# Third tiles of the last two experts of a mixture of experts multiplied and scattered apart

**Profiler page.** The page is one execution under the profiler, slowest core; times in us unless marked ns, Lnnn a source line. Parts: engine busy times, 40 slices in busy tenths (PEclk is TensorE's granted clock), DMA queues, the critical chain, the costliest instruction groups (busy, mean ns, idle before and its releaser), DMA issues. The chain is left out here.

```text
span 1698.9 us, 24413 instructions
## 1 busy us (share of the span) xinstructions
PE 1534.0 (90%) x8304; PEld 1018.9 (60%) x8304; DVE 1069.2 (63%) x2656; ACT 839.8 (49%) x1341; POOL 531.8 (31%) x348
## 2 busy tenths in 40 slices
PE   7899999979999997779956799899879999999996
PEld 4566666565644444479954555555554666677774
DVE  5699999754887867636656888888764451222221
ACT  3688888734566672312206777777632222111110
POOL 0112110004000000401113999999513226132323
PEclk9999999989999999889988999999989999999999
DMA  7443432006443314467736879898332002244441
GB/s 253 161 125 113 130 96 65 27 26 210 99 112 105 98 55 155 156 220 251 255 137 243 313 273 324 272 321 282 122 123 101 1 7 95 81 134 146 140 144 12
DMA packets 135623, 254.17 MB, mean 150 GB/s; under 512 B 29755, under 2 KB 67536, under 8 KB 126160
## 3 DMA queue, kind: packets, MB, share of 16 engines
q1 hardware_dynamic: 124320, 241.24, 43.1%
q0 software_dynamic: 10128, 10.35, 2.3%
q10 hardware_dynamic: 1056, 1.05, 0.2%
HBM read 202.82 MB, written 54.52 MB: 151 GB/s over the span
## 5 line engine op out<-in xcount | busy, mean ns | idle before, releaser
L667 DVE CUSTOM_DVE_ANT_0 X<-pS,M 128x512 f32<-128x512 f32 x512 | 340.6, 690 | 60.0 <-POOL M L594 37.2
L617 PE MATMUL pT<-ident,X 128*128 128x128 f32 x2048 | 305.5, 272 | 2.8 <-ACT PT L705 2.8
L608 PE MATMUL pS<-k,q 65*128 65x512 f32 (+1 forms) x512 | 254.1, 496 | 46.1 <-DVE mx L667 32.8
L594 POOL TENSOR_TENSOR M<-C,M 128x2048 f32<-128x2048 f32 x63 | 286.1, 4582 | 5.9 <-DMA M<-in_fside_Bx16xSxS 5.5
L617 PEld LDWEIGHTS pT<-ident,X 128*128 128x128 f32 x2048 | 253.9, 140 | 42.5 <-ACT X L695 3.8
L468 PE MATMUL pO<-PT,V 128*17 128x512 f32 x1536 | 200.6, 598 | 1.0 <-ACT OT L898 1.0
L608 PEld LDWEIGHTS pS<-k,q 65*128 65x128 f32 (+1 forms) x512 | 97.9, 191 | 164.7 <-DVE mx L667 101.1
L868 DVE TENSOR_REDUCE nm<-pS 128x1 fp32r<-128x512 f32 x256 | 163.7, 685 | 38.8 <-PE pS L808 29.6
L695 ACT ACTIVATE X<-X,nm 128x512 f32<-128x512 f32 x256 | 164.1, 712 | 24.8 <-POOL nm L576 24.6
L695 ACT ACTIVATE X<-X,mx 128x512 f32<-128x512 f32 x256 | 165.1, 716 | 3.8 <-DVE mx L667 3.5
L679 DVE COPY PT<-pT 128x1024 f32<-128x1024 f32 x128 | 156.2, 1220 | 6.7 <-PE pT L617 6.7
(11 more groups left out here) (319 smaller groups left out, 2152.0 us busy)
## 6 DMA issues: line engine op xcount, KB each, us to landing
M<-in_fside_Bx16xSxS SPq DMA_DIRECT2D x64, 1024.0 KB, 7.2
w<-in_L_ffn_ew SPq DMA_DIRECT2D x48, 512.0 KB, 5.5
w<-in_L_ffn_W SPq DMA_DIRECT2D x23, 1024.0 KB, 5.4
q<-q_stacks SPq DMA_DIRECT2D x192, 64.0 KB, 3.6
k<-k_stacks SPq DMA_DIRECT2D x128, 64.0 KB, 3.0
k_stacks<-hi SPq DMA_DIRECT2D x24, 256.0 KB, 2.4
q_stacks<-hi SPq DMA_DIRECT2D x24, 256.0 KB, 2.1
q_stacks<-lo SPq DMA_DIRECT2D x24, 256.0 KB, 2.1
```

The source lines that it names most:

```text
L594: eng.tensor_tensor(M[:, slot], C[:, b % 2], M[:, slot], ALU.subtract).then_inc(s_m, 1)
L608: eng.matmul(pS[:, qt % 2, :], of, by, start=True, stop=True).then_inc(s_s, 1)
L617: ins = eng.transpose(pT[:, kt, qt * P:(qt + 1) * P], X[:, t % 3, qt, kt * P:(kt + 1) * P], self.ident[:])
L667: eng.tensor_tensor_reduce(X[:, i % 3, qt, :], pS[:, qt % 2, :], M[:, slot, qt, :], 2.0 if not per_group else 1.0, HIGHEST if not per_grou ...
```

**Timings so far.**

| | us |
|---|---|
| time before, median of 3 runs | 1699.03 (1698.71 to 1701.14) |
| the profiled execution's own time | 1700.69 |
| its span | 1698.9 |
| TensorE busy in the span | 1534.0 (90%) |
| GpSimd busy in the span | 531.8 (31%) |
| last scatter's start in the span | 1690.85 |

**Reference program.**

```python
B, T, D, H, E, K, S = (4, 1024, 256, 512, 16, 2, 2)
N = flat.shape[0]                                  # 4 x 512 = 2048 here
capacity = math.ceil(N * K / n_experts * 1.25)     # 320
...
def per_expert(gid, w1, w3, w2):
    match = topi == gid
    assigned = match.any(-1)
    w_tok = jnp.sum(jnp.where(match, weights, 0.0), -1)
    wm = jnp.where(assigned, w_tok, -jnp.inf)
    vals, idx = jax.lax.top_k(wm, capacity)
    valid = assigned[idx]
    xs = flat[idx]
    y = _swiglu(xs, w1, w3, w2) * jnp.where(valid, vals, 0.0)[:, None]
    return (idx, y)
idxs, ys = jax.vmap(per_expert)(jnp.arange(n_experts), ew1, ew3, ew2)
out = jnp.zeros_like(flat).at[idxs.reshape(-1)].add(ys.reshape(-1, Dx))
shared = jax.vmap(lambda w1, w3, w2: _swiglu(flat, w1, w3, w2))(sw1, sw3, sw2)
out = out + shared.mean(0)
```

**Patch.** The last two experts (14 and 15) are called `alone`. Each of them has its third tile multiplied right after its own two full tiles, into its own half of a PSUM tile of its own, evacuated by its own VectorE instruction of 64 rows, and scattered right after its two full tiles' scatters. Expert 15's scatters wait for all three of expert 14's. In all pairs the scatter of the first expert's third tile is given 64 rows of addresses instead of 128; the second's keeps 128. At the end GpSimd also waits for the last expert's full tiles to have landed.

```diff
@@ -2034,11 +2034,14 @@
             out = self.out.rearrange("b s d -> (b s) d")
             LOADS = (3 + len(CAP_TILES) + 1) * 16
 
+            def alone(i):
+                return i >= E1 - 2
+
             def first_tile(i):
-                return i // 2 * 5 + i % 2 * 2
+                return i // 2 * 5 + i % 2 * (3 if alone(i) else 2)
 
             def tiles(i):
-                return [first_tile(i) + j for j in range(2 + i % 2)]
+                return [first_tile(i) + j for j in range(2 + (1 if alone(i) else i % 2))]
 
             with nc.Block() as block:
                 @block.sync
@@ -2072,11 +2075,11 @@
                                 ins = eng.matmul(py[:, n % 2, 0:D], g[:, i % 3, m, j * P:(j + 1) * P], w2[:, i % 4, m, :],
                                                  start=(m == 0), stop=(m == MF - 1))
                             ins.then_inc(s_y, 1)
-                        if i % 2 == 1:
+                        if i % 2 == 1 or alone(i):
                             n = first_tile(i) + 2
                             need(eng, s_yb, n - 1)
                             for m in range(MF):
-                                for part, e in enumerate((i - 1, i)):
+                                for part, e in ([(i % 2, i)] if alone(i) else enumerate((i - 1, i))):
                                     ins = eng.matmul(py[part * (P // 2):(part + 1) * (P // 2), n % 2, 0:D], g[:, e % 3, m, THIRD:CAP],
                                                      w2[:, e % 4, m, :], start=(m == 0), stop=(m == MF - 1))
                             ins.then_inc(s_y, 1)
@@ -2130,7 +2133,8 @@
                                                compute_op=ALU.add).then_inc(sem, 16)
 
                     def scatter_third(i, part):
-                        scatter(third_id[:, i // 2 % 2, 2 * part:2 * part + 1], y3[:, i // 2 % 2, :], s_st3)
+                        rows = slice(0, P // 2) if part == 0 else slice(0, P)
+                        scatter(third_id[rows, i // 2 % 2, 2 * part:2 * part + 1], y3[rows, i // 2 % 2, :], s_st3)
 
                     eng.wait_ge(s_out, 16 * B)
                     for i in range(E1):
@@ -2139,15 +2143,21 @@
                             need(eng, s_st3, 32 * pair)
                         else:
                             eng.wait_ge(s_st[0], 32 * (pair + 1))
+                            if alone(i):
+                                eng.wait_ge(s_st3, 32 * pair + 16)
                         for j in range(2):
                             eng.wait_ge(s_yb, first_tile(i) + j + 1)
                             scatter(xs[:, i % 4, j, D:ROW], ys[:, i % 2, j, :], s_st[i % 2])
-                        if i % 2 == 1:
+                        if alone(i):
+                            eng.wait_ge(s_yb, first_tile(i) + 3)
+                            scatter_third(i, i % 2)
+                        elif i % 2 == 1:
                             eng.wait_ge(s_yb, first_tile(i) + 3)
                             scatter_third(i, 1)
                             eng.wait_ge(s_st[1], 32 * (pair + 1))
                             eng.wait_ge(s_st3, 32 * pair + 16)
                             scatter_third(i, 0)
+                    eng.wait_ge(s_st[1], 32 * (E1 // 2))
                     eng.wait_ge(s_st3, 32 * (E1 // 2))
 
                 @block.vector
@@ -2176,6 +2186,11 @@
                                 eng.wait_ge(s_y, n + 1)
                                 if j == 2:
                                     need(eng, s_st3, 32 * (a // 2 - 1))
+                                if j == 2 and alone(a):
+                                    rows = slice(a % 2 * (P // 2), (a % 2 + 1) * (P // 2))
+                                    eng.tensor_scalar(y3[rows, a // 2 % 2, :], py[rows, n % 2, 0:D], third_id[rows, a // 2 % 2, 1:2], None,
+                                                      ALU.mult).then_inc(s_yb, 1)
+                                    continue
                                 if j < 2:
                                     to, weight = ys[:, a % 2, j, :], xs[:, a % 4, j, ROW:ROW + 1]
                                 else:
```

**After the run.** New time over old: 0.9984, so close to no change.

The changed kernel takes 1697.82 us (median of 20 runs, 1696.17 to 1700.74); beside it the kernel before took 1700.12 (20 runs, 1697.36 to 1704.3). The ratio of the two is 0.9984 with a 95% interval of 0.9977 to 0.999; by it the change takes 2.7 us less, between 1.7 and 3.9 (the two medians lie 2.3 apart). A landing is counted from the start of a scatter on GpSimd until the DMA is done; PEld rows are TensorE's weight loads: the matrix loaded so is held while the other streams through, and its columns are called stationary.

A forecast was written before the change was run, and what follows sets the result against it. TensorE was taken to set the pace until the last down products, then the scatters on GpSimd. 1.8 added minus 3.53 saved gave about -1.7 us, so 1697.3 us, range 1695.8 to 1699.0.

The forecast's parts named there:

- Without the wait for the scatter ahead to land, the last scatter starts 3.53 earlier: End of the GpSimd chain: expert 14's third-tile scatter moves into 7.81 us of idle time, minus 3.53 us.
- Expert 14's third tile alone costs about 1.8 on TensorE's path: TensorE, before expert 15's up products: eight instructions, sized 1.73 us, allowed up to 1.88, move everything behind back about 1.8.
- Two third tiles side by side take 1.88, and one alone no less than about that: Third-tile products on TensorE: the pair takes 1.88 us in the chain; one alone was sized 1.73, up to 1.88.
- The bank of PSUM that expert 14's third tile needs is free in time: Before expert 14's third tile: evacuation from 1671.04 us, taking 0.48, ends before TensorE finishes full tiles at 1672.65; no new wait.
- Expert 15's third tile hides behind the two scatters ahead: End of the chain: expert 15's own third tile costs no more than the pair did and hides behind two scatters.
- The final landing is alike, as again 64 rows land last: After the last scatter: the final landing should be alike, as again 64 rows land last; no change in time.
- The way to the other side: the last scatter queues behind two full ones and lands up to 4.1 later: Last scatter: landing up to 6.8 us against least 2.7, 4.1 more, about 1701.4; slower by over 0.2% had chance 0.04.
- The shorter lists of the earlier pairs are off the path: Scatters of the earlier pairs: shorter address lists are off the path, since TensorE sets the pace there.

**Why the prediction was right, but for two terms.**

The main cause of the measured gain is that the last scatter no longer waits for another to land. Before, expert 14's third tile was scattered last, 3.53 us after the scatter of expert 15's third tile began, since it had to wait for that one's landing. Now it is scattered in expert 14's own turn, and the chain ends with three scatters 1.87 us apart. With the products taken apart but the order of scatters left alone, the kernel took 1703.97 us against 1700.93 before; with the order changed too, and the address lists of the pairs ahead as before, it took 1697.46 against the same 1700.93. The change itself takes 1697.82 against 1700.12. The forecast of a gain of about 1.7 us lies at the edge of the interval of 1.7 to 3.9; the traces put the gain of the two last experts at 2.29. That the time forecast, 1697.3, comes within 0.5 us is in part luck: the time before that it started from, 1699.03, was 1.1 below the median of the later 20 runs, and the gain it took off was 0.6 too small.

- *Without the wait for the scatter ahead to land, the last scatter starts 3.53 earlier.* It did: from expert 15's first scatter to the last one it took 7.26 us before and 3.74 after, 3.52 less. GpSimd had room for the scatter that was moved: it still idles 8.16 us ahead of expert 15's first scatter.
- *Expert 14's third tile alone costs about 1.8 on TensorE's path.* The mechanism held, but the size missed, even against the 1.88 that was allowed for: from expert 14's down products to expert 15's the chain took 10.96 us before and 13.03 after, 2.07 more. The product takes 1.87, and expert 15's up products behind it take 6.67 in the chain instead of 6.47. At both places TensorE changes its stationary columns, from 128 to 64 and back, and its weight loads pause there for 0.33 and 0.38 us. Sizing by half of two full tiles (1.73) left these changes out; that they make up all of the difference was not tried by itself. The earlier pairs of the trace before show the same: from a pair's down products to the next up products it was 5.42 us there (1653.70 to 1659.12), and 3.45 where no third tile stood between (1669.04 to 1672.49), so 1.97 could have been read.
- *Two third tiles side by side take 1.88, and one alone no less than about that.* One alone took 1.87, so a second one beside it costs no time. The Trainium skill, page TensorEngine Tiling (Array Packing), section Theoretical Speedup, gives a speedup of up to two for packing products side by side where a dimension is at most 64. The trace agrees with that rule: 16 instructions took 1.88 us side by side, and 8 took 1.87 alone.
- *The bank of PSUM that expert 14's third tile needs is free in time.* It was: the evacuation that it waits for began at 1670.22 and took 0.48, and TensorE was through with the full tiles at 1671.84.
- *Expert 15's third tile hides behind the two scatters ahead.* It did: its evacuation began at 1687.05 and took 0.49, and its scatter started at 1688.61, 0.30 after GpSimd was through with the scatter ahead of it.
- *The final landing is alike, as again 64 rows land last.* This step failed. The tile that is scattered last now is expert 15's, and it has no rows to write: its packets moved 0.00 MB and landed in 2.7 us, where expert 14's moved 0.07 MB in 3.7. From the start of the last scatter to the end of the span it took 8.05 us before and 7.19 after, 0.86 less. When the last scatter of the kernel before was given the addresses without rows, behind the same wait, it took 7.14. The trace before already shows the bytes: 0.00 MB for the scatter of expert 15's third tile, 0.07 for that of expert 14's. The step took the tile's size for its content.
- *The way to the other side: the last scatter queues behind two full ones and lands up to 4.1 later.* It landed 1.0 sooner. This does not test the queueing, as the two ahead of it moved no bytes either (0.00 MB in 432 packets for the three). Expert 14's third tile does, as it is now scattered right behind two full tiles that land in 3.8 each, the second of them still under way: it lands in 3.1, no later than the same 64 rows with 64 addresses did at the end of the kernel before, behind scatters without bytes.
- *The shorter lists of the earlier pairs are off the path.* They are: with 128 addresses put back in these pairs the changed kernel took 1697.46 us against 1700.93 before, no less of a gain, and from expert 1's up products to expert 14's down products it is 196.70 us both with these long lists and with short ones.

In sum 2.1 - 3.5 - 0.9 = -2.3, where 1.8 - 3.5 = -1.7 was forecast. The two errors, 0.3 and 0.9, go opposite ways and partly cancel, which is luck. The rest of the difference between the two profiled spans, 0.81 us, is no part of the change: it lies ahead of the first scatter, in code that is the same, and two kernels that are the same up to their last scatter stood 2.3 us apart there.

**What to carry to other kernels.**

At the end of a program a DMA that waits for another's landing stands on the path with the whole wait: here the second scatter started 3.53 us after the first, where one that waits for nothing starts 1.87 after. Moving it to where GpSimd idled saved 3.52, more than the 2.1 that it cost to give up two products side by side. By this account such a pair is worth taking apart only where it ends the program; in the pairs ahead, where TensorE sets the pace, the product apart should only add, which was not run. Before a transfer is priced by its shape, look at the bytes that it moved: with addresses that come from data it may move none. The 0.86 of the last landing thus hangs on these inputs: with rows in expert 15's third tile it should be gone, which was not run.

**What the runs showed of the hardware.**

- In the last two pairs the landing of a third tile's scatter goes by its list of addresses and by what it writes. With 128 addresses it lands 2.7 us after its start with nothing to write and 3.7 or 3.6 with 64 rows of 1 KB (144 packets); with 64 addresses it lands in 2.5 with nothing to write, as the one that starts at 1663.51 us in the changed kernel does, and in 3.1 with those rows (80 packets). Addresses that write nothing are thus not free: 64 of them beside 64 rows cost 0.5 to 0.6.
- The Trainium skill, page DMA: Bandwidth & Descriptors, section Anatomy of one DMA — SWDGE (gpsimd) path, counts about 2.0 us per DMA and the bytes at 436 GB/s on top. An estimate by that page for 64 rows is 0.15 us on top; the traces show 2.5 to 2.7 with nothing to write and 0.6 (64 addresses) to 1.0 (128 addresses) on top for this adding scatter, and the measurement decides.
- GpSimd needs 1.56 us to issue a scatter of 128 addresses and 1.42 for 64: half the list saves a tenth. VectorE needs as long for 64 rows of 256 as for 128 (0.47 to 0.49 and 0.48 us).
